# An attention and mixture-of-experts block: preparation moved into the step program, two weight groups split in place, first modulation applied in PSUM

## The edit

The preparation block is gone: its work stands in the steps of the attention block, in the same order on each engine, with semaphores in place of the barrier. Shift and scale of the first norm (SA, CA) are computed turned, with channels on partitions, by 32 matmuls, and are kept in `mod_col`. ScalarE normalises a tile in one pass, TensorE turns it, and ScalarE applies scale and shift to the four chunks in PSUM, where VectorE did two passes on the tile before. The other four rows are computed between steps -30 and -13. W_qkv is split by group; groups 0 and 1 are split straight into the buffers that the projection reads, while 2 and 3 are staged; all four are still stored for later batches. GpSimd fills the constant rows of the stacks, and adds a product to the deviation.

```diff
-LOAD_W = {project_step(i, 0) - (10 if i else 5): i for i in range(GROUPS)}
-LOAD_MOD1 = {norm_step(b, 0) - 4: b for b in range(B)}
+LOAD_W = {project_step(i, 0) - 10: i for i in range(2, GROUPS)}
+FIRST_STEP, LAST_STEP = min(LOAD_X), max(SECOND_L)
+MOD_COL = norm_step(0, 0) + 1
+SPLIT = {MOD_COL: 0, -33: 1, -29: 2, -24: 3}
+SPLIT_OUT = {-32: 0, -27: 1, -23: 2, -17: 3}
+MOD_LOAD = {-36: 2, -35: 3, -26: 4, -20: 5}
+MOD_ROW = {-30: 2, -25: 3, -19: 4, -13: 5}
+FIXED = {-35 + 3 * n: (0, n) for n in range(1 + HG)} | {-9 + 2 * n: (1, n) for n in range(1 + HG)}
...
@@ TensorE
+                    def modulation_columns(k):
+                        if k == 0:
+                            pe.wait_ge(silu_step, 4)
+                        pe.wait_ge(raw_mod_in[k], 16)
+                        for d in range(C):
+                            for c in range(C):
+                                at = (C * k + d) * B
+                                mm = nc.tensor.matmul(y_ps[:, at:at + B], raw_mod[k][:, c, d * P:d * P + P], c_den[:, c, :],
+                                                      start=(c == 0), stop=(c == C - 1))
+                        mm.then_inc(mod_ps, 1)
...
-                            pe.wait_ge(w_parts_in[i % 2], 32 * (i // 2 + 1))
+                        if t == 0 and i < 2:
+                            pe.wait_ge(w_split, i + 1)
+                        elif t == 0:
+                            pe.wait_ge(w_parts_in[i % 2], 32 * (i // 2))
@@ ScalarE
+                    def normalise(b, t):
...
+                        nc.scalar.activation(x_hat[:, :], x_in[:, u % 2, :], ACT.Identity, bias=rstd[:, u % 2, 2:3],
+                                             scale=rstd[:, u % 2, 1:2]).then_inc(x_hat_ready, 1)
                     def first_norm(b, t):
...
+                        for c in range(C):
+                            nc.scalar.activation(turned[:, c, :], turned[:, c, :], ACT.Identity,
+                                                 bias=mod_col[:, SA, c, b:b + 1], scale=mod_col[:, CA, c, b:b + 1])\
+                                .then_inc(h_scaled, 1)
...
+                    def load_raw_w(g):
+                        act.dma_start(raw_w[g], w_qkv_t[:, :, 384 * g:384 * g + 384]).then_inc(raw_w_in[g], 16)
+                    def high_weights(g):
+                        act.wait_ge(raw_w_in[g], 16)
+                        nc.scalar.copy(w_hi[g], raw_w[g]).then_inc(w_split_hi, 1)
@@ VectorE
-                    def normalise(b, t):
...
-                        nc.vector.scalar_tensor_tensor(out=x_hat[:, :], in0=x_in[:, u % 2, :],
-                                                       scalar=mean_var[:, u % 2, 0:1], in1=mod_b[:, CA, :],
-                                                       op0=ALU.subtract, op1=ALU.mult).then_inc(x_hat_ready, 1)
...
-                        nc.vector.scalar_tensor_tensor(out=x_hat[:, :], in0=x_hat[:, :],
-                                                       scalar=rstd[:, u % 2, 1:2], in1=mod_b[:, SA, :],
-                                                       op0=ALU.mult, op1=ALU.add).then_inc(h_ready, 1)
+                    def low_weights(g):
+                        dve.wait_ge(w_split_hi, g + 1)
+                        nc.vector.tensor_tensor(w_lo[g], raw_w[g], w_hi[g].bitcast(f32), ALU.subtract).then_inc(w_split, 1)
```

More of the change, by code:

```diff
@@ L81 @@
 LOAD_RES = {step - 2: bt for step, bt in SECOND.items()}
-FIRST_STEP, LAST_STEP = min(LOAD_MOD1), max(SECOND_L)
+FIRST_STEP, LAST_STEP = min(LOAD_X), max(SECOND_L)
[4 more added lines that the diff above has]
+MOD_ROW = {-30: 2, -25: 3, -19: 4, -13: 5}
+MOD_OUT = {step + 2: k for step, k in MOD_ROW.items()}
+FIXED = {-35 + 3 * n: (0, n) for n in range(1 + HG)} | {-9 + 2 * n: (1, n) for n in range(1 + HG)}
 TIMELINE = range(FIRST_STEP, LAST_STEP + 1)
@@ L192, in adaln_block @@
             neg_half = sb("neg_half", [P, 1])
-            mod_b = sb("mod_b", [P, 4, D])
+            mod_b = sb("mod_b", [P, 2, D])
+            mod_col = sb("mod_col", [P, 2, C, B])
             x_in = sb("x_in", [P, 2, D])
@@ L215, in adaln_block @@
             y_ps = part.enter_context(nc.psum_tensor("y_ps", [P, QC], f32))
[L219 to L231, removed]
+            flat = lambda ap: ap.rearrange("p a b -> p (a b)")
@@ new lines, in adaln_block @@
+            by_chunk = lambda ap: ap.rearrange("p (c n) -> p c n", c=C)
+            y_flat, probs_flat = flat(y_t[:, :, :]), flat(probs[:, :, :, :].rearrange("p a b q -> p a (b q)"))
+            stage = [flat(stack_t[:, 1, s, :, :]) for s in range(2)]
+            raw_w = [by_chunk(ap) for ap in (y_flat[:, 0:1536], y_flat[:, 1536:3072], probs_flat[:, 2048:3584],
+                                             flat(w_out[:, :, :])[:, 0:1536])]
+            w_hi = [w_parts[:, 0, 0, :, :], w_parts[:, 1, 0, :, :], by_chunk(stage[0][:, 0:1536]),
+                    by_chunk(stage[1][:, 0:1536])]
@@ new lines, in adaln_block @@
+            w_lo = [w_parts[:, 0, 1, :, :], w_parts[:, 1, 1, :, :], by_chunk(stage[0][:, 1536:3072]),
+                    by_chunk(stage[1][:, 1536:3072])]
+            raw_mod = [by_chunk(probs_flat[:, 0:2048]),
+                       by_chunk(flat(prob_sum[:, :, :, :].rearrange("p a b q -> p a (b q)")))]
+            mod_row = {GA: x1[0:B, 0, :], SB: x1[0:B, 1, :], CB: flat(h2_t[0:B, :, :]), GB: y_t[0:B, G - 1, 0:QC]}
+            mod_sign, mod_size = mod_b[0:B, 1, :], h2[0:B, :]
+            masks_f = mod_b[:, 0, 0:2 * P].rearrange("p (k n) -> p k n", k=2)
@@ L232, in adaln_block @@
+            c_in, ident_in, const_in = sem("c_in"), sem("ident_in"), sem("const_in")
+            raw_w_in = [sem(f"raw_w_in{g}") for g in range(G)]
+            w_split_hi, w_split, w_split_out = sem("w_split_hi"), sem("w_split"), sem("w_split_out")
             raw_mod_in = [sem("raw_mod_in0"), sem("raw_mod_in1")]
-            const_ready, w_lo_out, w_hi_out = sem("const_ready"), sem("w_lo_out"), sem("w_hi_out")
+            masks_ready, fixed_rows = sem("masks_ready"), sem("fixed_rows")
             silu_step, mod_ps, mod_step, mod_ready, mod_out = (
@@ L235, in adaln_block @@
                 sem("silu_step"), sem("mod_ps"), sem("mod_step"), sem("mod_ready"), sem("mod_out"))
[L237 to L328, removed]
-                            dve.wait_ge(mod_step, step)
-                            nc.vector.scalar_tensor_tensor(out=row, in0=sign, scalar=-1.0, in1=size,
-                                                           op0=ALU.add, op1=ALU.mult).then_inc(mod_ready, 1)
-                @block.tensor
[L333 to L338, removed]
-                        for c in range(C):
-                            mm = nc.tensor.matmul(ring[0:B, k % 2, :], c_den[:, c, :], raw_mod[k % 2][:, c, :],
-                                                  start=(c == 0), stop=(c == C - 1))
-                        mm.then_inc(mod_ps, 1)
@@ L373, in load_w @@
                     def load_w(i):
[L374 to L378 removed]
+                        if i == 2:
+                            sp.wait_ge(w_split_out, 16 * 2 * G)
+                        sp.wait_ge(qkv_ps, NT * (i - 1))
                         for k in range(2):
@@ L387, in load_x @@
                         sp.dma_start(x_in[:, u % 2, :], x_tiles[u, :, :]).then_inc(x_in_s[u % 2], 16)
-                    def load_mod1(b):
-                        if b:
-                            sp.wait_ge(h_ready, b * NT)
-                        for k in (SA, CA):
-                            sp.dma_start(mod_b[:, k, :], mod_dram[k, b:b + 1, :].to_broadcast([P, D]))\
-                                .then_inc(mod1_in, 16)
                     def load_mod2(b):
@@ L400, in load_mod2 @@
                             sp.wait_ge(x1_out, 16 * b * NT)
-                            sp.dma_start(w_out[:, :, :], w_o_t).then_inc(w_out_in, 16)
+                        else:
+                            sp.wait_ge(mod_out, 64)
+                            sp.wait_ge(w_split, G)
+                        sp.dma_start(w_out[:, :, :], w_o_t).then_inc(w_out_in, 16)
                         sp.dma_start(x1[:, 1, :], mod_dram[GA, b:b + 1, :].to_broadcast([P, D])).then_inc(gate_in, 16)
@@ L423, in stack_parts @@
                             sp.wait_ge(st_ps, STEPS * (i - 2) + (12 + 4 * j if j < 2 else STEPS))
+                        if i == 1 and j == 0:
+                            sp.wait_ge(w_split_out, 16 * 2 * G)
                         if G * i + j >= 2:
@@ L431, in stack_parts, with load_mod, mod_row_out @@
                                     .then_inc(stack_in[j % 2], 16)
-                    for step in TIMELINE:
-                        if step in LOAD_MOD1:
-                            load_mod1(LOAD_MOD1[step])
+                    def load_mod(k):
+                        if k >= 2:
+                            sp.wait_ge(mod_ps, k - 1)
+                        sp.dma_start(raw_mod[k % 2], w_mod[:, :, k, :]).then_inc(raw_mod_in[k % 2], 16)
```

(173 more changed lines are left out.)

30 lines of the change are left out of this document (8 added, 22 removed).

## What the kernel has to compute

```python
mod = (_silu(L0_c) @ L0_wmod).reshape(L0_c.shape[0], 6, 1, -1)
sa, ca, ga, sb, cb, gb = (mod[:, 0], mod[:, 1], mod[:, 2], mod[:, 3], mod[:, 4], mod[:, 5])
ga = (2 * (ga >= 0) - 1) * jnp.maximum(jnp.abs(ga), 0.25)
gb = (2 * (gb >= 0) - 1) * jnp.maximum(jnp.abs(gb), 0.25)
h = _layernorm(x, axis=-1) * (1 + ca) + sa
x = x + ga * _L0_attn_ref(h, L0_attn_W_qkv, L0_attn_W_o)   # rope, 16 heads, causal softmax
h = _layernorm(x, axis=-1) * (1 + cb) + sb
x = x + gb * _L0_ffn_ref(h, ...)                            # top 2 of 16 experts
return x
```

## The kernel as it stood

| | |
|---|---|
| median of 3 runs | 1778.48 us (1777.18 to 1782.76) |
| profiled execution: time, span | 1778.51 us, 1776.7 us |
| PE busy | 1513.0 us (85% of the span) |
| VectorE (DVE) busy | 1317.2 us (74%) |
| ScalarE (ACT) busy | 759.4 us (43%) |
| GpSimd (POOL) busy | 755.6 us (43%) |
| mean granted TensorE clock | 0.925 of full speed |

### Profiler output for the unedited kernel

How to read it: one execution, slowest core, us unless ns; L and a number is a source line. 1 busy time by engine, 2 the same in 40 slices (tenths; PEclk the granted TensorE clock), 3 DMA queues, 4 the chain that set the end, 5 groups by cost and what they waited for, 6 DMA issues and landing times. The chain is left out here.

```text
span 1776.7 us, 28526 instructions
## 1 busy us (share of the span) xinstructions
PE 1513.0 (85%) x9300; PEld 1059.7 (60%) x9300; DVE 1317.2 (74%) x2563; ACT 759.4 (43%) x1223; POOL 755.6 (43%) x644
## 2 busy tenths in 40 slices
PE   5379999989999988999997999999873899999900
PEld 0266666656666655656665565665443899999900
DVE  5377778877677887777788767678638777777778
ACT  1014445433345543344543434455410366666622
POOL 3112554343344434333543433354612677777500
PEclk9789999989999998999999999999975799999955
DMA  7654435434332453434335342433129255444389
GB/s 253 233 159 137 125 90 148 137 90 150 112 129 86 137 160 99 157 96 131 117 116 160 107 155 84 125 90 108 60 82 402 86 186 168 147 146 142 124 322 381
DMA packets 127841, 263.59 MB, mean 148 GB/s; under 512 B 15448, under 2 KB 69208, under 8 KB 126704
## 3 DMA queue, kind: packets, MB, share of 16 engines
q1 hardware_dynamic: 105456, 185.60, 32.7%
q0 software_dynamic: 13088, 45.10, 7.7%
q10 hardware_dynamic: 9184, 31.46, 4.4%
HBM read 176.07 MB, written 86.03 MB: 148 GB/s over the span
## 5 line engine op out<-in xcount | busy, mean ns | idle before, releaser
L767 DVE TENSOR_REDUCE neg_max<-ring 128x1 f32<-128x512 f32 (+3 forms) x768 | 405.1, 550 | 48.8 <-PE ring L537 32.5
L664 ACT ACTIVATE probs<-ring 128x1024 f32<-128x1024 f32 (+3 forms) x384 | 310.8, 811 | 234.8 <-PE ring L567 173.2
L532 PE MATMUL ring<-stack_t 96*128 96x512 f32 (+3 forms) x768 | 301.2, 414 | 8.2 <-DVE parts L834 8.2
L993 POOL TENSOR_TENSOR rope_a<-rope_a,rope_b 128x256 f32<-128x256 f32 x128 | 127.5, 996 | 392.2 <-DVE rope_b L853 392.2
L509 PE MATMUL ring<-w_parts,h_hi 128*128 128x384 f32 x1024 | 277.1, 352 | 2.1 <-DMA w_parts<-w_dram 2.0
L562 PE MATMUL ring<-stack_t 128*128 128x512 f32 (+3 forms) x768 | 254.0, 398 | 7.7 <-ACT probs L664 3.4
L978 POOL TENSOR_TENSOR prob_sum<-prob_sum,probs 128x1024 f32<-128x1024 f32 (+3 forms) x128 | 232.6, 1817 | 24.9 <-ACT probs L664 23.8
L532 PEld LDWEIGHTS ring<-stack_t 96*128 96x128 f32 x768 | 147.5, 197 | 153.7 <-issue 67.0
L509 PEld LDWEIGHTS ring<-w_parts,h_hi 128*128 128x128 f32 x1024 | 183.8, 195 | 3.1 <-DVE h_lo L827 3.0
L509 PE MATMUL ring<-w_parts,h_lo 128*128 128x384 f32 x512 | 174.2, 340 | 0.0
L583 PE MATMUL y_ps<-probs,v_tok 128*32 128x512 f32 (+3 forms) x1536 | 168.6, 512 | 2.3 <-ACT probs L664 2.3
(11 more groups left out here) (158 smaller groups left out, 2527.2 us busy)
## 6 DMA issues: line engine op xcount, KB each, us to landing
stack_t<-stack_dram SPq DMA_DIRECT2D x384, 128.0 KB, 3.0
stack_dram<-parts SPq DMA_DIRECT2D x64, 512.0 KB, 2.7
w_parts<-w_dram SPq DMA_DIRECT2D x32, 768.0 KB, 6.2
w_sb<-y_dram SPq DMA_DIRECT2D x32, 512.0 KB, 8.6
x_in<-x SPq DMA_DIRECT2D x32, 256.0 KB, 3.4
x<-x SPq DMA_DIRECT2D x32, 256.0 KB, 3.3
x_dram<-x SPq DMA_DIRECT2D x32, 256.0 KB, 2.8
h_dram<-h SPq DMA_DIRECT2D x32, 256.0 KB, 2.0
```

Of the source, the lines that this page charges most:

```text
L532: mm = nc.tensor.matmul(ring[:, BANK[use], 0:width], stack_t[0:MROW, i % 2, 0, h, qt * P:qt * P + P], stack_t[0:MROW, i % 2, 1, h, kc * 51 ...
L664: nc.scalar.activation(probs[:, step % PROBS, :, q0:QC], ring[:, bank:bank + 2, q0:QC], ACT.Exp)\
L767: nc.vector.tensor_reduce(neg_max[:, which, t, h:h + 1], ring[:, BANK[use], 0:width], AX.X, ALU.max, negate=True).then_inc(s_max, 1)
L993: nc.gpsimd.tensor_tensor(rope_a[:, t % 2, :], rope_a[:, t % 2, :], rope_b[:, :], ALU.add)\
```

## A guess before measuring

The prediction took the chain through the engines to set the pace up to the first exponential, and TensorE later (busy 279.95 of 300 us). Its sum was 1778.5 - 50 + 14 = 1742 us, range 1729 to 1757.

## Timing with the edit

The kernel now needs 1.5% less time.

The changed kernel takes 1749.28 us (median of 4 runs, 1746.09 to 1752.48) against 1777.9 us before (median of 4), a ratio of 0.9846 with a 95% interval of 0.9822 to 0.987. The profiled execution is the one of 1746.09 us; its span is 1744.0 us, 32.7 less than before. It was the fastest of the four, so its trace shows some 3 us more gain than the median.

What follows compares the result with a forecast made beforehand.

Steps and rivals of the forecast that it cites:

- the main term: Start of attention: stores, barrier and reloads leave the way to the first projection, which brings about 50 us.
- The first projection: End of preparation: it was estimated to start at 21 to 23 us instead of 72.35 us.
- the turned products: Ahead of the first projection: 64 loads of 128 weight columns at 0.18 us, about 11 us, half under the second piece's load.
- The give-back in the fill: Pipeline fill up to the first exponential: moved preparation work and changed tile work give back 14 us.
- the four modulation rows: In the fill: about 6.5 us of TensorE each, up to 26 us, mostly falling into its gaps.
- the splits, stores and constant rows: In the fill: three splits, the stores and the constant rows run beside the first projections; no separate size given.
- ScalarE's added work: Each tile's norm: ScalarE gains some 2 us, while VectorE loses two passes of 0.75 us.
- The later stretch: After the fill: no change, since ScalarE is busy only 131.62 of 300 us there.
- The slower way that the forecast weighed: Fill gives back 25 us; ScalarE delays exponentials in 24 later tiles, 48 us: about 1802 us; chance of slower 0.03.

## Afterwards

### Why the prediction came out 7 us too low

The forecast was 1742 us in a range of 1729 to 1757; the kernel takes 1749.28 us. The direction and the main term were right, and three sizes were off. Two of them were forecast too low by some 15 us together and the third took back about 10, so that the sum came this close is in part luck.

**The main cause** is the earlier start of the step program. The first projection starts at 26.55 us instead of 72.35 us, and 21.5 us of these 45.8 are left at the first exponential (148.64 us before, 127.11 us after), of the 32.7 us by which the profiled span is shorter. With that start kept, and the first norm of batches 1 to 3 put back on VectorE, the kernel still took 0.9892 of the time before: by the two ratios (0.9892 and 0.9846, of 1777.9 us) 19.2 of the 27.4 us. With the modulation rows, the splits and their stores put back ahead of the first projection, which then waits for the stores, it took 1766.06 us, and the first exponential came at 141.0 us. So sharing the steps with this work is worth 13.9 us against that arrangement. In the kernel before with only its norm moved to ScalarE, barrier and preparation block kept, the first exponential came at 154.9 us. The 13.9 us between these two belong to the rest of the change together: no barrier, no reload through DRAM, turned products, another order of loads, constant rows moved to the fill. Which of these counts most was not run. The moved norm takes some 6 us back in the fill, which leaves the 21.5.

**The first projection (forecast 21 to 23 us, found 26.55 us).** The term that was mis-sized is the turned products, put at 11 us with half of it under the load of the second modulation piece. They took 14.0 us, 32 matmuls in 6.99 and 6.97 us, and TensorE did not wait for the second piece at all, so they stand on the path whole, from 8.81 to 22.63 us. One load and product took 0.22 us where 0.18 was assumed. The Trainium skill's page "TensorE: Matmul & The Clock Gate" (section LDWEIGHTS (loading the stationary operand)) says that the time to load weights goes by their columns; the trace agrees, as with only 4 columns moving the loads of 128 columns were busy for 6.90 of the 6.99 us. What followed the products, scale, cast and low part of the first tile, took another 3.9 us. The miss stayed at about 4 us only because the first product started at 8.81 us and not at the 14.87 us that the forecast named, with its inputs now loaded ahead of the constants.

**The give-back in the fill (forecast 14 us, found 24.3 us).** This is the step that failed most. The forecast let the four modulation rows fall mostly into TensorE's gaps, and the splits, stores and constant rows run beside the first projections: it took the fill, the stretch between the first projection and the first exponential, for a place with room. With rows, splits and stores taken out of the fill it was 83.2 us instead of 100.6, so they cost 17.3 of the 24.3 us. The other 7.0 agree with the 6.4 us by which the fill grew in the kernel before when only its norm was moved to ScalarE; with the norm of batch 0 alone put back on VectorE the fill was 4.9 us shorter. TensorE is busy 75.5 of the 100.6 us, so it does not set the pace there alone; that a chain through all engines does, on which each engine's extra work in program order can stand, is argued from this. One wait of before, which the sum did not count, is gone: the load of the second group's split weights was issued at 101.66 us ahead of the last tile of x, and VectorE waited 3.69 us for that tile; the second group's weights are now split in place. What this is worth was not run by itself. Which piece of the preparation costs most stays open: without the four modulation rows, 17.8 us of TensorE, the fill shrank by only 4.1 us in the traced execution, because the granted clock over it fell from 0.90 to 0.77, while the medians differ by 12.4 us.

**ScalarE's added work (forecast some 2 us for each tile).** Right in size: 0.82 us for the pass over the tile and 1.48 us for the four chunks. The Trainium skill's page "ScalarE: Activation LUTs" (section Step-by-step: what each stage is for) describes scale and bias per partition as part of the same instruction; the trace agrees, as the pass that takes off the mean and scales is one instruction of 0.82 us, and scale and shift of a chunk are one of 0.43 us on average, where VectorE had two passes of 0.75 us for both.

**The later stretch (forecast no change, found 9.7 us less in the trace).** TensorE is busy 280 of 300 us there, and the forecast took the rest for waits that the change would not touch. But in six of the 16 groups of steps, those that normalise the next batch, TensorE waited 26.6 us for VectorE's second pass; with ScalarE doing the norm, it waited 4.5 us for that. Other waits grew, for exponentials by 7.2 us: all of TensorE's waits in these groups fell from 44.3 to 35.9 us, and the groups became 9.3 us shorter. Putting the norm of batches 1 to 3 back on VectorE brought the six groups from 475.7 to 485.1 us (485.0 before) and cost 8.2 us by the ratios. One trace does not give the size: three other kernels with the same instructions from the first to the last exponential took 1129.5, 1135.7 and 1136.3 us there, against 1128.9 in this trace and 1138.6 before. The slower way that the forecast weighed, ScalarE's work delaying the exponentials by 2 us in each of 24 tiles, exists, but it is small: the 7.2 us above.

The forecast for the fill was too low by 10 us and for the first projection by about 4; the unforeseen gain later took back most of it in the trace. The traced execution was the fastest of its four, which makes up the rest of the distance to the median.

### What to carry to other kernels

A preparation stage with a barrier is worth opening up, but price the work that moves into a pipeline's fill as if it stood on the chain there: of the 31.2 us by which sharing the steps brought the first projection forward (57.77 to 26.55 us), 17.3 were paid back in the fill. An engine that is 90% busy can still wait on one particular tile; its waits in the stretch concerned say more than its busy share, but they have to be added up, as other waits grow when one is taken away. When two passes are moved or undone, look also at when they free their input.

### What the runs showed of the hardware

Work taken off TensorE in a stretch where it was not the limit slowed what stayed. Between the first projection and the first exponential the granted clock was 0.90 over 100.6 us with the four modulation rows computed there, and 0.90 in two other traces with the same instructions in this stretch; without the rows it was 0.77 over 96.5 us, in one trace. Within the changed kernel's stretch the twelve 128x384 products of one tile took 4.1 us at a granted clock of 0.50, the 1.2 GHz level (42.77 to 46.90 us, soon after a wait of 3.67 us) and 2.4 us at 1.00, the 2.4 GHz level (67.64 to 70.00 us, right behind a modulation row of 4.81 us). The Trainium skill's page "TensorE: Matmul & The Clock Gate" (section What's actually happening) says that the clock follows how busy TensorE has been; the two windows agree. The clock column needs care at the start of this trace: it reads 1.00 from 26.55 to 30.76 us, where the twelve products took 4.2 us, as long as at 0.50. From 33 us on the two means are 0.89 and 0.75.

Between the first and the last exponential, kernels with the same instructions there took 1128.9, 1129.5, 1135.7 and 1136.3 us, so a difference of a few microseconds in one trace of this stretch is not a cause by itself.

With batches 1 to 3 normalised on VectorE, freeing x after the second pass instead of the first, 24 times, came with 5.4 us more in the six groups (490.5 against 485.1 us) and 0.0034 more by the ratios, 6 us. The intervals overlap (0.9902 to 0.995 and 0.9865 to 0.9919), and the six groups of kernels with the same instructions in them differ as much (475.7 to 482.0 us), so the size is not settled. That each such wait of SyncE also holds the loads and stores queued behind it is argued from the program order and was not run by itself.
